# A decoder layer with experts: own orders for the first and last token steps, a written-out expert stage, four add semaphores

**Trace summary.** The page is one execution under the profiler, slowest core; times in us unless marked ns, Lnnn a source line. Parts: engine busy times, 40 slices in busy tenths (PEclk is TensorE's granted clock), DMA queues, the critical chain, the costliest instruction groups (busy, mean ns, idle before and its releaser), DMA issues. The chain is left out here.

```text
span 1188.7 us, 26474 instructions
## 1 busy us (share of the span) xinstructions
PE 1032.7 (87%) x5474; PEld 763.2 (64%) x5475; DVE 797.4 (67%) x1924; ACT 749.1 (63%) x2546; POOL 805.4 (68%) x670
## 2 busy tenths in 40 slices
PE   4788999999989989999999876479999999999893
PEld 3566666666666666666666655357777777677672
DVE  4589999899899999998998987323333333333331
ACT  3677887888878878878888774234444444344341
POOL 1167887887888878878878877335555555555555
PEclk9889999999999999999999987679999999999996
DMA  6111212212112112112121121646665665665654
GB/s 212 33 33 65 84 37 74 71 36 84 62 36 91 55 41 87 55 58 69 55 80 48 52 88 46 193 85 99 107 102 97 102 100 98 98 104 92 97 99 49
DMA packets 82904, 94.43 MB, mean 79 GB/s; under 512 B 13011, under 2 KB 74163, under 8 KB 82870
## 3 DMA queue, kind: packets, MB, share of 16 engines
q0 software_dynamic: 27168, 37.05, 18.0%
q1 hardware_dynamic: 55270, 55.69, 16.4%
q10 hardware_dynamic: 432, 1.31, 0.3%
HBM read 45.94 MB, written 48.06 MB: 79 GB/s over the span
## 5 line engine op out<-in xcount | busy, mean ns | idle before, releaser
L465 POOL TENSOR_TENSOR av<-prob,kv 128x1024 f32<-128x1024 f32 x128 | 362.4, 2854 | 0.5 <-ACT prob L683 0.4
L1002 PE MATMUL bank<-w_gu,prod 128*128 x576 | 201.6, 473 | 17.0 <-issue 15.0
L490 POOL DMA_INDIRECT expert_rows<-row,row_u x128 | 128.7, 1006 | 104.1 <-DVE row_u L1262 68.5
L524 POOL DMA_INDIRECT out_x<-av,token x72 | 111.1, 1543 | 92.5 <-issue 29.7
L1164 DVE TENSOR_REDUCE attn<-av 128x64 f32<-128x1024 f32 x128 | 155.2, 1213 | 12.2 <-POOL av L465 9.1
L1359 DVE COPY av<-bank 88x256 f32<-88x256 f32 x144 | 60.6, 421 | 150.2 <-PE bank L1010 150.1
L1136 DVE TENSOR_REDUCE bank<-prod 128x64 f32<-128x1024 f32 x128 | 153.0, 1218 | 0.0
L1130 DVE TENSOR_TENSOR prod<-bank,kv 128x1024 f32<-128x1024 f32 x128 | 150.0, 1213 | 4.3 <-PE bank L800 4.3
L1002 PEld LDWEIGHTS bank<-w_gu,prod 128*128 128x128 f32 x576 | 109.7, 193 | 63.5 <-issue 27.2
L1017 PE MATMUL bank<-w_d,av 88*128 x576 | 149.0, 381 | 0.0
L752 ACT ACTIVATE prod<-bank 128x176 f32<-128x176 f32 x144 | 45.7, 317 | 122.8 <-PE bank L1002 122.8
(11 more groups left out here) (176 smaller groups left out, 2403.1 us busy)
## 6 DMA issues: line engine op xcount, KB each, us to landing
prod<-expert_rows SPq DMA_DIRECT2D x144, 136.5 KB, 2.4
w_gu<-in_w_gu SPq DMA_DIRECT2D x16, 352.0 KB
expert_rows<-padding SPq DMA_DIRECT2D x16, 273.0 KB
xin<-in_x SPq DMA_DIRECT2D x32, 128.0 KB, 3.1
ctx_t<-in_ctx_t SPq DMA_DIRECT2D x32, 128.0 KB, 2.3
xres<-in_x SPq DMA_DIRECT2D x32, 128.0 KB, 2.3
out_x<-x SPq DMA_DIRECT2D x32, 128.0 KB
w_d<-in_w_d SPq DMA_DIRECT2D x16, 176.0 KB
```

The lines of the kernel that those rows point to most:

```text
L465: nc.gpsimd.tensor_tensor(o, pr.unsqueeze(2).to_broadcast([P, QH, XD, XH]), vv.unsqueeze(1).to_broadcast([P, QH, XD, XH]), ALU.mult).then_ ...
L490: pl.indirect_dma_start(rows_dram, bass.IndirectOffsetOnAxis(ap=row_u[T.p][:, k:k + 1], axis=0), row3[T.p][:, :], None).then_inc(scat_done ...
L524: pl.indirect_dma_start(out, bass.IndirectOffsetOnAxis(ap=token[b][:, :], axis=0), ye[b], None, compute_op=ALU.add).then_inc(add_done[b % ...
L1002: last = mm(bank[2 + p][:, 0:2 * INNER], xeT[p][:, k, :], w_gu[:, bass.ds(e, 1), k, :].rearrange("p e n -> p (e n)"), start=(k == 0), stop ...
```

**Timings so far.**

| | us |
|---|---|
| median of 3 runs | 1191.39 |
| lowest, highest | 1190.56, 1192.61 |
| the profiled execution, its own time | 1190.75 |
| its span, first to last instruction | 1188.7 |
| busy: TensorE, VectorE, ScalarE, GpSimd | 1032.7, 797.4, 749.1, 805.4 |
| TensorE's first up product of the expert stage | starts at 778.85 |
| last add in the chain of waits | 1178.48, 3.70 long |

**Task.**

```python
x = x + retention(layernorm(x), wqkv, wg, wo, gn_weight, gn_bias)
x = x + cross(layernorm(x), ctx, ctx, Wq, bq, Wk, bk, Wv, bv, Wo, bo)
x = x + ffn(layernorm(x), w_gate, wg, wu, wd, sg, su, sd)
# cross: 16 heads of 16, scores between the heads of one token
score = einsum('bshd,bsgd->bshg', Q, K); weight = softmax(score)
attn = einsum('bshg,bsgd->bshd', weight, V)
# ffn: 16 experts, top 4, inner size 176, shared expert of 352
top_w, top_i = top_k(softmax(x @ w_gate.T), 4)
act = silu(einsum('th,ehi->tei', x, wg)) * einsum('th,ehi->tei', x, wu)
routed = einsum('te,tei,eih->th', routing_weight, act, wd)
shared = silu(x @ sg) * (x @ su) @ sd
```

**Change tried.**

- `steps` takes a `fill` for steps 0 to 3 and a `drain` for steps 31 to 35. GpSimd, ScalarE, TensorE and VectorE get such functions: the same operations, in an order of their own for each engine. Steps 4, 5, 30 and the loop stay.
- The zero rows behind the experts are issued by two queues, eight by SyncE and eight by ScalarE; VectorE gives the word for them (`tails`) before the attention sums of the last tile; GpSimd waits for them before the last tile's scatters, as before.
- The adds into out_x use four semaphores in turn (AB = 4) instead of two, so that the add four tiles before must have landed, not the add two tiles before. The counts in the table are worked out for four.
- TensorE's expert stage is written out over 144 tiles; before, eight tiles a group, 16 groups in a loop, and three expert numbers read again at each group's start.
- ScalarE's `route_exp` waits in addition for the row_out of the tile before.

```diff
+AB = 4
+TAILS = 8
-        add_done = [sem(f"add_done{p}") for p in range(2)]
+        add_done = [sem(f"add_done{p}") for p in range(AB)]
-        def steps(eng, body):
-            for c in range(LOOP0):
+        def steps(eng, body, fill=None, drain=None):
+            if fill:
+                fill()
+            for c in range(FILL if fill else 0, LOOP0):
                 body(0, c)
...
-            for c in range(LOOP0 + 2 * LOOPS, NT + STAGES - 1):
+            for c in range(LOOP0 + 2 * LOOPS, NT - 1 if drain else NT + STAGES - 1):
                 body(0, c)
+            if drain:
+                drain()
...
-                for e in range(E):
+                for e in range(TAILS):
                     r = sp.value_load(tail_i[0:1, e:e + 1], min_val=0, max_val=ROWS - 2 * P)
...
-            def add_rows(j, half, b):
-                landed = pl.value_load(table[0:1, 2, bass.ds(j, 1)], min_val=16, max_val=16 * (NET // 2 + 1))
-                alone(pl, add_done[(b + 1) % 2], landed)
-                alone(pl, add_done[b % 2], 16 * (half + 1))
+            def add_rows(j, turn, b):
+                k = b % AB
+                landed = pl.value_load(table[0:1, 2, bass.ds(j, 1)], min_val=16, max_val=16 * (NET // AB + 1))
+                for other in range(AB):
+                    if other < k:
+                        alone(pl, add_done[other], landed + 16)
+                    elif other > k:
+                        alone(pl, add_done[other], landed)
+                alone(pl, add_done[k], 16 * (turn + 1))
                 alone(pl, S["meta_out"], j + 1)
                 alone(pl, S["ey_out"], j + 1)
...
             def route_exp(T):
+                past(act, S["row_out"], T.t)
...
+            def tails():
+                act.wait_ge(S["tail_out"], 1)
+                for e in range(TAILS, E):
...
-            expert_group(0)
-            with pe.Fori(1, NET // GROUP - 1) as n:
-                expert_group(n)
-            expert_group(NET // GROUP - 1, last=True)
-            e_down(NET - 1, expert_of(NET - 1), 1)
+            behind, ahead = None, expert_of(1)
+            for j in range(NET):
+                if j + 1 < NET:
+                    e_up(j + 1, ahead, (j + 1) % 2)
+                further = expert_of(j + 2) if j + 2 < NET else None
+                if j + 2 < NET:
+                    e_turn(j + 2, (j + 2) // XB, (j + 2) % XB)
+                e_turn2(j, j % 2)
+                if j > 0:
+                    e_down(j - 1, behind, (j + 1) % 2)
+                behind, here, ahead = here, ahead, further
+            e_down(NET - 1, behind, (NET - 1) % 2)
```

The end of VectorE's and GpSimd's drain (Z[1] is the last tile, Z[2] the one before):

```diff
+                rows_pick(Z[2])
+                tails()
+                a_sum(Z[1], 0)
+                top_rec(Z[2])
+                a_sum(Z[1], 1)
+                soft_rec(Z[1])
+                shared_mul(Z[2])
+                a_sum(Z[1], 2)
+                a_sum(Z[1], 3)
+                a_norm(Z[1])
+                residual2(Z[1])
...
+                dve.wait_ge(S["tail_out"], 1)
+                rows_pick(Z[1])
+                rows_out(Z[1])
+                shared_mul(Z[1])
...
+                scatter(Z[2], 3)
+                pl.wait_ge(S["fill_out"], 16 * (E + 2 * SPARE))
+                scatter(Z[1], 0)
+                scatter(Z[1], 1)
+                scatter(Z[1], 2)
+                scatter(Z[1], 3)
```

More of the change, by code:

```diff
@@ L512, in step, with fill @@
                 at(T[4], scatter, 3)
-            steps(pl, step)
-            def add_rows(j, half, b):
-                landed = pl.value_load(table[0:1, 2, bass.ds(j, 1)], min_val=16, max_val=16 * (NET // 2 + 1))
-                alone(pl, add_done[(b + 1) % 2], landed)
-                alone(pl, add_done[b % 2], 16 * (half + 1))
+            def fill():
+                A = [tile_at(0, t) for t in range(4)]
+                ln_shift(A[0], 0)
+                ln_shift(A[1], 0)
+                pl.wait_ge(S["prep"], 1)
+                rot_sum(A[0])
+                group_affine(A[0])
+                rot_sum(A[1])
+                gate(A[0])
+                ln_shift(A[0], 1)
+                ln_shift(A[2], 0)
+                ln_shift(A[3], 0)
+                group_affine(A[1])
+                rot_sum(A[2])
+                gate(A[1])
+                values(A[0], 0)
+                ln_shift(A[1], 1)
+                values(A[0], 1)
+                values(A[0], 2)
+                values(A[0], 3)
+                group_affine(A[2])
+                gate(A[2])
+                ln_shift(A[0], 2)
@@ new lines, in drain @@
+            def drain():
+                Z = [None] + [tile_at(0, NT - t) for t in range(1, 6)]
+                rot_sum(Z[2])
+                ln_shift(Z[3], 1)
+                values(Z[4], 0)
+                values(Z[4], 1)
+                ln_shift(Z[1], 0)
+                values(Z[4], 2)
+                values(Z[4], 3)
+                group_affine(Z[2])
+                gate(Z[2])
+                ln_shift(Z[2], 1)
+                scatter(Z[5], 0)
+                ln_shift(Z[4], 2)
+                rot_sum(Z[1])
+                values(Z[3], 0)
+                values(Z[3], 1)
+                values(Z[3], 2)
+                values(Z[3], 3)
+                scatter(Z[5], 1)
+                scatter(Z[5], 2)
+                scatter(Z[5], 3)
+                group_affine(Z[1])
+                gate(Z[1])
+                values(Z[2], 0)
+                ln_shift(Z[3], 2)
+                ln_shift(Z[1], 1)
+                values(Z[2], 1)
+                values(Z[2], 2)
+                values(Z[2], 3)
+                scatter(Z[4], 0)
+                scatter(Z[4], 1)
+                scatter(Z[4], 2)
+                scatter(Z[4], 3)
+                ln_shift(Z[2], 2)
+                values(Z[1], 0)
+                values(Z[1], 1)
+                values(Z[1], 2)
+                values(Z[1], 3)
+                scatter(Z[3], 0)
+                scatter(Z[3], 1)
+                scatter(Z[3], 2)
+                scatter(Z[3], 3)
+                ln_shift(Z[1], 2)
+                scatter(Z[2], 0)
+                scatter(Z[2], 1)
+                scatter(Z[2], 2)
+                scatter(Z[2], 3)
[4 more added lines that the diff above has]
+                scatter(Z[1], 3)
@@ new lines, in _ @@
+            steps(pl, step, fill, drain)
+            def add_rows(j, turn, b):
[7 more added lines that the diff above has]
+                alone(pl, add_done[k], 16 * (turn + 1))
@@ L531, in _ @@
             pl.wait_ge(S["pad_token_out"], 1)
-            for p in range(2):
+            for p in range(AB):
                 pl.indirect_dma_start(out, bass.IndirectOffsetOnAxis(ap=pad_token[:, :], axis=0), padding[:, 0:D], None,
@@ L739, in step, with fill @@
                 at(T[0], gate_exp)
-            steps(act, step)
+            def fill():
+                A = [tile_at(0, t) for t in range(4)]
+                ln_log(A[0], 0)
+                ln_rstd(A[0], 0)
+                ln1_out(A[0])
+                ln_log(A[1], 0)
+                copy_t(A[0], xT1[:, :, :], S["xT1_ps"], S["xT1_sb"])
+                ln_rstd(A[1], 0)
+                act.wait_ge(S["tables_in"], 16 * 8)
+                rot_copy(A[0])
+                pass_copy(A[0])
+                gate_relu(A[0])
+                gate_exp(A[0])
+                ln_log(A[2], 0)
+                gate_square(A[0])
+                ln1_out(A[1])
+                gate_ln(A[0])
+                value_copy(A[0])
+                copy_t(A[1], xT1[:, :, :], S["xT1_ps"], S["xT1_sb"])
+                gate_rec(A[0])
+                group_sums(A[0])
+                gate_relu(A[1])
+                group_log(A[0])
+                group_rstd(A[0])
+                gate_exp(A[1])
+                gate_square(A[1])
+                group_norm(A[0])
+                rot_copy(A[1])
+                ln_rstd(A[2], 0)
+                value_copy(A[1])
+                pass_copy(A[1])
+                ln_center(A[0], 1, S["x1_out"])
+                ln_square(A[0], 1, x1)
+                ln_log(A[0], 1)
+                ln_rstd(A[0], 1)
+                ln2_out(A[0])
+                gate_ln(A[1])
+                copy_t(A[0], xT2[:, :, :], S["xT2_ps"], S["xT2_sb"])
+                gate_rec(A[1])
+                ln1_out(A[2])
+                kv_copy(A[0])
+                ln_log(A[3], 0)
+                ln_rstd(A[3], 0)
+                group_sums(A[1])
+                copy_t(A[2], xT1[:, :, :], S["xT1_ps"], S["xT1_sb"])
+                ln1_out(A[3])
+                group_log(A[1])
+                group_rstd(A[1])
+                gate_relu(A[2])
+                group_norm(A[1])
+                pass_copy(A[2])
+                rot_copy(A[2])
+                soft_exp(A[0])
+                gate_exp(A[2])
+                ln_center(A[1], 1, S["x1_out"])
+                ln_square(A[1], 1, x1)
+                value_copy(A[2])
+                ln_log(A[1], 1)
+                ln_rstd(A[1], 1)
```

(286 more changed lines are left out.)

263 lines of the change are left out of this document (235 added, 28 removed).

**Effect.** The kernel now needs 2.4% less time.

The changed kernel takes 1162.88 us (median of 4 runs, 1161.99 to 1166.58) against 1192.0 us of the kernel before beside it (1190.56 to 1194.36): ratio 0.976, 95% interval 0.9743 to 0.9778. In the profiled executions the span falls from 1188.7 to 1160.2 us, by 28.5 us. Faster, but by less than forecast: 1140 us was the prediction, 1161 us the end of its range.

A forecast was written before the change was run, and what follows sets the result against it. Waits were taken to bound expert stage, drain and fill, with TensorE limiting the expert stage after the change and the loop between unchanged: 1191.4 - 31 - 12 - 8 = 1140 us, range 1122 to 1161.

The forecast's parts named there:

- The expert stage, forecast 31 us less: Expert stage, 778.85 us to the span's end: TensorE becomes the limit at 2.49 us a tile, 379 us instead of 410.
- the 9 us of slow clock and hiccups: Expert stage: 5 us of slow clock at its start and 4 us of remaining hiccups, added to 359 us of tiles.
- That adds would lag before and keep up afterwards: Expert stage: two adds in flight lag at 2.5 us a tile; with four, GpSimd at 1.53 us an add keeps up.
- The zero rows, forecast 12 us less with the tighter drain: Drain: GpSimd waits 12.2 us for zero rows; asking earlier, from two queues, with the tighter order saves 12 us.
- The fill, forecast 8 us less: Fill: VectorE does 3.35 us of work between 20 and 40 us; the chain through one tile stays, so only 8 us.
- The strongest way to a slower time: Fill and drain orders make engines wait in turn, adds land in about 9 us each: about 1200 us; chance of slower 0.04.

**Why the prediction was wrong.**

**The main cause of the gain.** The expert stage went from 409.9 to 372.2 us between TensorE's first up product and the end, and that is more than the whole change in span (28.5 us). Before, adds into out_x, at most two in flight and all landed at each new expert, set the pace: 391.9 us from the first add to the last, 2.74 us a tile. With up to four allowed TensorE sets it, at 2.49 us a tile. Of the 37.7 us, 25.9 lie between TensorE's first and last up product (384.9 to 359.0 us) and 11.8 behind it (25.0 to 13.2 us), where adds that lag have to run on. Both parts of that change are needed for the whole, and they do not add up: the stage takes 409.9 us with two semaphores and the loop, 414.7 us with two and written-out code, 389.5 us with four and the loop, 370.9 to 372.5 us with four and written-out code. Four semaphores alone gain 20.4 us; written-out code gains 17 to 19 us on top of them and nothing with two. With these two changes alone, all token steps in the old order, the kernel took 1153.85 us against 1187.13 us beside it (ratio 0.9724).

**The expert stage, forecast 31 us less: right in mechanism, 6.7 us too small.** The forecast was 359 us for the tiles, 5 us of slow clock at the start, 4 us of hiccups and 11 us behind the last product. The mis-sized term is the 9 us of slow clock and hiccups. From first to last up product it measured 359.0 us with both included: 143 steps at 2.49 us are 356.1, so the two cost 2.9 us, nearly all of it in the first three tiles (788.01 to 798.27 us, 2.8 us over the pace). The end was right: 13.2 us from the last up product, where one tile and 11 us make 13.5.

**That adds would lag before and keep up afterwards: right.** GpSimd was taken to be able to keep up with 1.53 us an add; at the new experts between 900 and 960 us it waited 3.3 to 3.6 us, and then sent adds as little as 1.85 us apart until it had caught up. Sent so, they land no later: after four adds 1.85 us apart the next expert's first add, which waits for all to land, went out 4.99 us behind the last of them, and 4.88 us where the adds before had come 2.27 us apart. That also means that no more than three were under way at once: four semaphores allow one more than GpSimd makes use of, though no run tried three. Of the two ways in which lagging adds cost time, stalling TensorE is the smaller: with four semaphores and TensorE's loop kept, first to last up product took 376.5 us instead of 384.9, and the end behind it 13.1 us instead of 25.0.

**The zero rows, forecast 12 us less with the tighter drain: wrong; the drain costs 3.0 us.** The step that failed is taking the length of a wait for its price. GpSimd waited 12.2 us for the zero rows, but the row numbers it also needs (where each row of the last tile goes) came 7.6 us after that wait began (755.42 to 763.05), and with the 0.8 us from there to the scatter only 3.7 us could be won. These were won, and more was lost on the chain to the row numbers, which came 13.4 us later than before: 6.2 us the fill had already lost, and 7.2 us are the drain's own. In the trace these are 3.0 us up to the last tile's attention products and 1.3 us within them, where the new orders make GpSimd wait; 3.0 us of ScalarE busy issuing zero-row stores (11.39 us for eight) while the last tile's copy was ready; 1.9 us of waiting for scatters that GpSimd now sends among the zero rows and that take 8.61 us to land; less 2.0 us won on TensorE. The losses to ScalarE's stores and to the scatters are not two prices: the scatter comes last, so that ScalarE without the stores would have waited for it instead. None of these was tried alone, and which of the new drain's parts causes how much stays open. With the old drain put back the kernel took 1161.59 us (ratio 0.9743, the intervals overlap) and the expert stage began 1.4 us earlier; over eight traces the stretch from the end of the fill to the expert stage is 3.3 us longer with the new drain on the mean.

**The fill, forecast 8 us less: wrong in sign; it costs 6.2 us.** The forecast saw idle VectorE time (3.35 us of work between 20 and 40 us) and held that the chain through one tile stays as it is. It does not: VectorE's preparation of tables and biases, on which the other engines wait, was put behind the load of the third token tile, which VectorE got at 19.06 us, and began at 19.73 instead of 9.69 us. With the preparation alone moved ahead of that load the first cross attention product came at 44.87 us instead of 53.10, the loop 8.3 us earlier, and the kernel took 1158.31 us at a ratio to the kernel before of 0.9713 instead of 0.976. What is left of the new fill is 2.1 us in one pair of traces, within the scatter of such traces, and not 8.

**The strongest way to a slower time.** As such the forecast named two things: orders that make engines wait in turn in fill and drain (10 us lost instead of 20 won), and adds that take about 9 us each to land. The first came true in size: 9.2 us lost instead of 20 won, 29 us off, against which the expert stage gave 6.7 us more. That is why the kernel took 1162.9 us and not 1140. The second did not come.

**What to carry to other kernels.**

A wait's length is not its price: look up what else the waiting instruction needs and when that comes, and count only the rest. When an order is written by hand, read each wait on a load against the time it lands, and put nothing that other engines depend on behind it. Two limits that lie close together (adds at 2.74 us a tile, TensorE at 2.49 plus its loop borders) must be lifted together for the whole gain: more semaphores alone gave 20.4 of 37.7 us, and a part that measures as worthless alone, like the written-out code with two semaphores, can be worth 17 us beside the other.

The Trainium skill, page "DMA: Bandwidth & Descriptors", section "Why a DMA increments its semaphore by 16 and not by 1", says to give each transfer in flight a semaphore of its own, since with a shared one the early parts of a later transfer can fill the count. That is why up to four adds in flight take four semaphores here; no run here lets two adds in flight share one, so none shows what that does.

**What the runs showed of the hardware.**

- A border of TensorE's loop of eight expert tiles cost 1.04 us: 0.78 us of standing still and 0.26 us of slower start.
- Adds of 128 rows of 1 KB took 3.7 to 4.5 us to land in the chain of waits of the kernel before. Sent 1.85 us apart they landed no later: all had landed within 4.99 us of the start of the last, against 4.88 us at 2.27 us apart. The DMA share rose from 0.62 to 0.67.
- A scatter of 128 rows beside 16 stores of zero rows took 8.61 us to land; 20 us later, without them, 2.63 us.
- Issuing eight stores whose address is read from memory kept ScalarE from its next operation for 11.4 us, 1.4 us a store, while eight on SyncE took 11.2 us beside it; on SyncE alone sixteen took 18.6 us before, 1.2 us a store.
